# First expert layer of a gated two-block model: gates multiplied into the relu, experts summed in PSUM

**Profile.** The page is one execution under the profiler, slowest core; times in us unless marked ns, Lnnn a source line. Parts: engine busy times, 40 slices in busy tenths (PEclk is TensorE's granted clock), DMA queues, the critical chain, the costliest instruction groups (busy, mean ns, idle before and its releaser), DMA issues.

```text
span 174.0 us, 3571 instructions
## 1 busy us (share of the span) xinstructions
PE 128.0 (74%) x1279; PEld 95.0 (55%) x1279; DVE 131.8 (76%) x408; ACT 73.8 (42%) x177; POOL 84.3 (48%) x79
## 2 busy tenths in 40 slices
PE   0397949993698528923391537879999899999991
PEld 0275736371475416712270434657788687878860
DVE  1788985989547997597979789967979966845552
ACT  3038236494276682363123211533454345343421
POOL 4553543658525394458809429930220799900000
PEclk9999999999569985895558555999999999999999
DMA  5999900000000000000000004724445356465301
GB/s 156 344 433 433 390 8 4 0 0 0 4 2 0 0 0 4 0 2 2 0 0 0 4 0 181 301 121 181 187 157 208 147 222 245 181 237 225 148 0 60
DMA packets 4963, 19.94 MB, mean 115 GB/s; under 512 B 554, under 2 KB 1066, under 8 KB 4434
## 3 DMA queue, kind: packets, MB, share of 16 engines
q1 hardware_dynamic: 4946, 19.72, 28.7%
HBM read 7.66 MB, written 0.52 MB: 47 GB/s over the span
## 4 chain that ended last, share of the span: by engine, by line
DVE 42%; PE 39%; ACT 6%; DMA 4%; issue 4%; POOL 3%; DVEq 0%; SPq 0%; POOLq 0%; ACTq 0%
DVE z L915 10%; PE bank L582 5%; PE bank L583 5%; PE bank L584 5%; PE bank L597 3%; DMA tile_weights<-w_split 3%; DVE stats L900 3%; DVE hidden_lo L1055 2%; DVE hidden_lo L1213 2%; DVE w L236 2%; PE bank L798 2%; PE bank L799 2%; PE bank L829 2%; POOL x_res L359 2%; PE bank L842 2%
## 5 line engine op out<-in xcount | busy, mean ns | idle before, releaser
L236 POOL TENSOR_SCALAR w<-slot_row,pos 128x512 f16<-128x512 f16 (+1 forms) x18 | 26.3, 1480 | 9.3 <-DVE pos L1156 9.3
L359 POOL TENSOR_TENSOR x_res<-x_res,expert_out 128x512 f32<-128x512 f32 x16 | 20.9, 1307 | 17.4 <-ACT expert_out L473 13.9
L1213 DVE SCALAR_TENSOR_TENSOR hidden_lo<-bank,hidden_hi 128x512 f16<-128x512 f32 x22 | 15.1, 688 | 11.8 <-ACT hidden_hi L555 11.7
L555 ACT ACTIVATE hidden_hi<-bank 128x512 f16<-128x512 f32 x22 | 13.1, 597 | 22.5 <-PE bank L817 22.5
L337 POOL TENSOR_TENSOR w_split<-w,w_split 128x512 f16<-128x512 f32 x16 | 18.5, 1177 | 7.6 <-ACT w_split L412 7.6
L915 DVE TENSOR_SCALAR z<-x_res,mean_var,rstd 128x128 f32<-128x128 f32 x32 | 20.2, 702 | 1.4 <-POOL rstd L328 1.4
L597 PE MATMUL bank<-early,z 128*128 128x128 f32 x32 | 8.4, 414 | 16.1 <-DVE z L915 16.0
L582 PE MATMUL bank<-sorted_hi,tile_weights 128*128 128x128 f16 x88 | 19.3, 219 | 0.9 <-DVE sorted_lo L1176 0.8
L817 PE MATMUL bank<-tile_is_expert,b_hi_lo 128*128 128x128 f16 x88 | 19.3, 219 | 0.0
L584 PE MATMUL bank<-sorted_hi,tile_weights 128*128 128x128 f16 x88 | 19.3, 219 | 0.0
L583 PE MATMUL bank<-sorted_lo,tile_weights 128*128 128x128 f16 x88 | 19.3, 219 | 0.0
(11 more groups left out here) (188 smaller groups left out, 416.2 us busy)
## 6 DMA issues: line engine op xcount, KB each, us to landing
tile_weights<-w_split SPq DMA_DIRECT2D x22, 512.0 KB, 3.0
w<-in_w_dram SPq DMA_DIRECT2D x2, 2048.0 KB, 15.7
w<-in_w_dram SPq DMA_DIRECT2D x1, 1024.0 KB, 7.4
attn_weights<-in_attn_dram SPq DMA_DIRECT2D x1, 1024.0 KB, 9.3
x_res<-in_x_dram SPq DMA_DIRECT2D x2, 256.0 KB, 3.7
early<-in_early_dram SPq DMA_DIRECT2D x1, 384.0 KB, 4.4
out_dram<-x_res SPq DMA_DIRECT2D x1, 256.0 KB, 2.0
out_dram<-x_res SPq DMA_DIRECT2D x2, 128.0 KB, 1.7
```

Of the source, the lines that this page charges most:

```text
L236: return eng.tensor_scalar(G[:, t, a:b], iotas[:, a:b], pos[:, t:t + 1], None, ALU.is_equal)
L359: pool.tensor_tensor(half(x, b), half(x, b), yg[:, u % 3, :].rearrange("p (k d) -> p k d", k=K), ALU.add).then_inc(s("x2"), 1)
L1213: v.scalar_tensor_tensor(hl[:, t % 2, :], h1_bank[t % 2][:, :], 0.0, hh[:, t % 2, :], ALU.max, ALU.subtract).then_inc(s("h1_lo"), 1)
```

**Timings so far.**

| | us |
|---|---|
| median of 3 runs | 174.56 (174.2 to 175.0) |
| the profiled execution's own time | 175.74 |
| its span in the profile | 174.0 |
| TensorE busy in the span | 128.0 |
| VectorE busy | 131.8 |
| ScalarE busy | 73.8 |
| GpSimd busy | 84.3 |

**Computes.**

```python
def _L0_ffn_ref(x, router_w, w1, w2):
    x_flat = x.reshape(-1, C)
    probs = jax.nn.softmax(x_flat @ router_w.T, axis=-1)
    weights, indices = jax.lax.top_k(probs, TOP_K)
    hidden = jax.nn.relu(jnp.einsum('nc,ecf->nef', x_flat, w1))
    out_all = jnp.einsum('nef,efc->nec', hidden, w2)
    sel = jnp.take_along_axis(out_all, indices[:, :, None], axis=1)
    return jnp.sum(sel * weights[:, :, None], axis=1).reshape(B, T, C)

x = x + jnp.tanh(g_xattn[0]) * _L0_xattn_ref(_layernorm(x), ctx_768, ...)
x = x + jnp.tanh(g_ffn[0])   * _L0_ffn_ref(_layernorm(x), ...)
x = x + jnp.tanh(g_xattn[1]) * _L1_xattn_ref(_layernorm(x), ctx_768, ...)
x = x + jnp.tanh(g_ffn[1])   * _L1_ffn_ref(_layernorm(x), ...)
```

**Patch.** The gates are written by VectorE into zero-padded columns, transposed by TensorE to one row per expert, and split into f16 high and low rows. For each unit a matmul with a one-hot column repeated (`esel`) spreads that expert's gate row over all 128 partitions into a PSUM bank. ScalarE evicts relu in f32 into one of eight buffers, VectorE multiplies it in place with the spread gate, ScalarE makes the f16 high part, GpSimd the low part. Down products of a half's eight experts accumulate in one PSUM bank, and VectorE adds that to the residual once per half. Spreads are issued two units ahead of the downs, ups six ahead. The extra casts of the last layer's weights on ScalarE move from between the units to behind them. The diff (the pieces of the issue order shortened):

```diff
+        NW, NHS = 4, 8
+        hS = wt[...].bitcast(F32).rearrange("p (u n) -> p u n", u=NHS)
-        hh = sb("hidden_hi", [P, 3, 512], F16)
-        hl = sb("hidden_lo", [P, 3, 512], F16)
-        yg = sb("expert_out", [P, 3, 512])
+        hh = sb("hidden_hi", [P, 4, 512], F16)
+        hl = sb("hidden_lo", [P, 4, 512], F16)
+        NH = 4
+        gw = sb("gate_columns", [P, B, K, P])
+        gTh = sb("gate_rows", [P, B, N], F16)
+        esel = sb("expert_rows", [P, X], F16)
-        h0_bank, y0_bank = (bank[2], bank[3], bank[6]), (bank[4], bank[5], bank[7])
+        h0_bank, g0_bank, y0_bank, gateT_bank = (bank[2], bank[3]), (bank[4], bank[5]), (bank[6], bank[7]), bank[0]
# GpSimd
-            def collect(u):
-                pool.wait_ge(s("y_gated_act" if gated_on_act(u) else "y_gated_dve"), gated_count(u))
-                pool.tensor_tensor(half(x, b), half(x, b), yg[:, u % 3, :]..., ALU.add).then_inc(s("x2"), 1)
+            def hidden0_lo(u):
+                pool.wait_ge(s("h_hi"), u + 1)
+                if u >= NH:
+                    pool.wait_ge(s("y_ps"), u - NH + 1)
+                pool.tensor_tensor(hl[:, u % NH, :], hS[:, u % NHS, :], hh[:, u % NH, :], ALU.subtract).then_inc(s("h_lo"), 1)
             for u in range(2 * X):
-                collect(u)
-                if u == 0:
-                    rstd(1, 1)
-                    w1_lo(6)
-                if u == X:
+                hidden0_lo(u)
+                if u == X + 1:
                     rstd(2, 0)
# ScalarE
-            def hidden0(u):
-                act.wait_ge(s("h_ps"), u + 1)
-                a.activation(hh[:, u % 3, :], h0_bank[u % 3][:, :], ACT.Relu).then_inc(s("h_hi"), 1)
-            def gated(u):
-                act.wait_ge(s("y_ps"), u + 1)
-                for k in range(K):
-                    last = a.activation(yg[:, u % 3, k * D:(k + 1) * D], y0_bank[u % 3][...], ACT.Copy, scale=gt[:, b * K + k, e:e + 1])
+            def relu0(u):
+                act.wait_ge(s("h_ps"), u + 1)
+                if u >= NHS:
+                    act.wait_ge(s("h_lo"), u - NHS + 1)
+                a.activation(hS[:, u % NHS, :], h0_bank[u % 2][:, :], ACT.Relu).then_inc(s("relu"), 1)
+            def hidden0_hi(u):
+                act.wait_ge(s("h_gated"), u + 1)
+                if u >= NH:
+                    act.wait_ge(s("y_ps"), u - NH + 1)
+                a.copy(hh[:, u % NH, :], hS[:, u % NHS, :]).then_inc(s("h_hi"), 1)
+            def gate_rows_hi(b):
+                act.wait_ge(s("gateT_ps"), b + 1)
+                a.copy(gTh[:, b, :], gateT_bank[:, :]).then_inc(s("gateT_hi"), 1)
# TensorE
+            def spread_gate(u):
+                pe.wait_ge(s("gateT"), b + 1)
+                if u >= 2:
+                    pe.wait_ge(s("h_gated"), u - 1)
+                mm(g0_bank[u % 2][:, :], esel[:, e:e + 1].to_broadcast([P, P]), gTh[:, b, :], start=True, stop=True).then_inc(s("gate_ps"), 1)
             def down0(u):
                 pe.wait_ge(s("h_lo"), u + 1)
-                if u >= 3:
-                    y_taken(u - 3)
                 for k in range(K):
-                    last = mm3(y0_bank[u % 3][...], hh[:, u % 3, ...], hl[:, u % 3, ...], ...)
+                    last = mm3(y0_bank[b][...], hh[:, u % NH, ...], hl[:, u % NH, ...], ..., start=e == 0 and k == 0, stop=e == X - 1)
+            for u in range(2, AHEAD):
+                up0(u)
+            gate_rows(0)
+            spread_gate(0)
+            spread_gate(1)
             for u in range(2 * X):
-                if u + 2 < 2 * X:
-                    up0(u + 2)
-                if u == X + 5:
+                if u == X + 4:
                     scores1(0)
                 down0(u)
-                if u == 3:
+                if u == 0:
                     transpose_z(1, 1)
+                if u == 2:
+                    logits(1, 1)
                 if u == 5:
-                    logits(1, 1)
-                if u == X + 3:
+                    gate_rows(1)
+                if u + 2 < 2 * X:
+                    spread_gate(u + 2)
+                if u + AHEAD < 2 * X:
+                    up0(u + AHEAD)
+                if u == X + 2:
                     transpose_z(2, 0)
             scores1(1)
# VectorE
-            def lo0(u):
-                v.scalar_tensor_tensor(hl[:, u % 3, :], h0_bank[u % 3][:, :], 0.0, hh[:, u % 3, :], ALU.max, ALU.subtract)
+            def gate_rows_lo(b):
+                dve.wait_ge(s("gateT_hi"), b + 1)
+                v.tensor_tensor(gTh[32:32 + X, b, :], gateT_bank[32:32 + X, :], gTh[32:32 + X, b, :], ALU.subtract).then_inc(s("gateT"), 1)
             def gated(u):
+                dve.wait_ge(s("gate_ps"), u + 1)
+                dve.wait_ge(s("relu"), u + 1)
+                v.tensor_tensor(hS[:, u % NHS, :], g0_bank[u % 2][:, :], hS[:, u % NHS, :], ALU.mult).then_inc(s("h_gated"), 1)
+            def second_out(b):
+                dve.wait_ge(s("y_ps"), (b + 1) * X)
+                v.tensor_tensor(half(x, b), y0_bank[b][...], half(x, b), ALU.add).then_inc(s("x2"), 1)
             for u in range(2 * X):
+                if u == 0:
+                    apply(1, 1)
+                if u == 5:
+                    gate_rows_lo(1)
                 if u + 2 < 2 * X:
-                    lo0(u + 2)
-                if not gated_on_act(u):
-                    gated(u)
+                    gated(u + 2)
...
                 if u == X:
-                    dve.wait_ge(s("x2"), X)
+                    second_out(0)
                     stats(2, 0)
...
             probs1_lo(0)
-            dve.wait_ge(s("x2"), 2 * X)
+            second_out(1)
             stats(2, 1)
```

More of the change, by code:

```diff
@@ L136, in gated_blocks_kernel @@
         w1s = sb("w1_split", [P, X, 2, 2, F1], F16)
-        NW = 4
+        NW, NHS = 4, 8
         wt = sb("tile_weights", [P, NW, 2, 2, F1], F16)
+        hS = wt[:, :, :, :, :].rearrange("p a b c n -> p (a b c n)").bitcast(F32).rearrange("p (u n) -> p u n", u=NHS)
         rth = sb("router_hi", [P, 2 * X], F16)
@@ L269, in last_user @@
             return next((j for j in range(i - 1, -1, -1) if which(j) == which(i)), None)
[L271 to L278, removed]
+        W1_EARLY = 6
+        AHEAD = 6
         @block.sync
@@ L315, in _ @@
             pool.memset(ones16[:, :], 1.0).then_inc(s("ones"), 1)
+            pool.memset(gw[:, :, :, :], 0.0).then_inc(s("gate_zero"), 1)
             pool.memset(b12s[:, :], 0.0).then_inc(s("b12_zero"), 1)
@@ L348, in _ @@
             rstd(1, 0)
-            for i in range(0, 6):
+            for i in range(W1_EARLY):
                 w1_lo(i)
-            def collect(u):
-                b = u // X
-                pool.wait_ge(s("y_gated_act" if gated_on_act(u) else "y_gated_dve"), gated_count(u))
-                if u:
-                    pool.wait_ge(s("x2"), u)
-                pool.tensor_tensor(half(x, b), half(x, b), yg[:, u % 3, :].rearrange("p (k d) -> p k d", k=K), ALU.add).then_inc(s("x2"), 1)
-            for u in range(2 * X):
-                collect(u)
-                if u == 0:
-                    rstd(1, 1)
-                    w1_lo(6)
-                if u == X:
+                if i == W1_EARLY - 1:
+                    rstd(1, 1)
+            def hidden0_lo(u):
[3 more added lines that the diff above has]
+                pool.tensor_tensor(hl[:, u % NH, :], hS[:, u % NHS, :], hh[:, u % NH, :], ALU.subtract).then_inc(s("h_lo"), 1)
+            for u in range(2 * X):
+                hidden0_lo(u)
+                if u == X + 1:
                     rstd(2, 0)
@@ L458, in _ @@
             lexp(0, 0)
-            def hidden0(u):
+            def relu0(u):
                 act.wait_ge(s("h_ps"), u + 1)
-                if u >= 3:
-                    act.wait_ge(s("y_ps"), u - 2)
-                a.activation(hh[:, u % 3, :], h0_bank[u % 3][:, :], ACT.Relu).then_inc(s("h_hi"), 1)
-            def gated(u):
-                e, b = u % X, u // X
-                act.wait_ge(s("y_ps"), u + 1)
-                if u >= 3:
-                    act.wait_ge(s("x2"), u - 2)
-                act.wait_ge(s("gates_made"), b + 1)
-                for k in range(K):
-                    last = a.activation(yg[:, u % 3, k * D:(k + 1) * D], y0_bank[u % 3][:, k * D:(k + 1) * D], ACT.Copy, scale=gt[:, b * K + k, e:e + 1])
-                last.then_inc(s("y_gated_act"), 1)
+                if u >= NHS:
[9 more added lines that the diff above has]
+                a.copy(gTh[:, b, :], gateT_bank[:, :]).then_inc(s("gateT_hi"), 1)
             def exp1(q):
@@ L487, in z_hi @@
                 a.copy(half(zh, b), half(z, b)).then_inc(s("z_hi"), 1)
-            hidden0(0)
+            relu0(0)
             w1_hi(4)
-            hidden0(1)
+            relu0(1)
             act.wait_ge(s("vo1_ps"), 1)
             a.activation(vo1h[:, :, :, :].rearrange("p b g d -> p (b g d)"), bank[7][:, :], ACT.Copy, scale=tg[:, 1:2]).then_inc(s("vo1_hi"), 1)
+            relu0(2)
```

(109 more changed lines are left out.)

**Estimate beforehand.** No one engine bounds the units; the end is set by when the second half's experts reach the residual, then a serial chain. 4.5 + 2 + 3 - 4 = 5.5 us, rounded to 5 slower: 179.5 us, range 173 to 186.

**After the run.** The edit cost 5.3% of the run time.

The changed kernel takes 183.27 us (median of 4 runs, 182.73 to 184.53) against 174.38 us before (173.3 to 175.0 in the same runs): ratio 1.0527, 95% interval 1.0445 to 1.0609, so 8.9 us slower. The profiled execution is one of the quicker ones after (182.74 us) and was one of the slower ones before (175.74 us), so the two traces show 6.8 us of the 8.9.

What follows compares the result with a forecast made beforehand.

Steps and rivals of the forecast that it cites:

- Spreads on TensorE: Among the units on TensorE: sixteen added spreads of 512 columns cost 3.4 to 6.9 us, taken as 4.5 us.
- The longer way from spread to down: Each unit's turn, at least 3.3 us, is delayed by VectorE's routing and normalization and GpSimd's rstd wait: 2 us added.
- A later start: At the layer's start, work ahead of the first down delays it some 6 us; early ups return half, leaving 3 us.
- 4 us given back behind the last down: Behind the last down, dropping the gating of products and GpSimd's adds shortens a tail of about 5 us by 4 us.
- The way to the other side: Early ups and PSUM sums remove TensorE's bank and buffer waits; layer ends some 4 us earlier, 170.5 us; faster: chance 0.20.

**Why the prediction was right in direction and short in size.**

The prediction said 179.5 us (range 173 to 186) and slower by 5; the kernel took 183.27 us, slower by 8.9. The direction was right. Of the causes, the longer way to a down was named, but the largest term was the spreads' own time on TensorE, and that was the smaller part. Its sum came as near as it did partly by luck: the spreads were put 2 to 3 us too high and the time given back at the end 2 us too high, and these two nearly cancel.

**The main cause.** A unit is one expert on one half of the tokens, and its up and its down are its two products on TensorE. VectorE takes the statistics of the experts' sums 7.0 us later in the first half (66.69 against 59.67 us) and 6.9 us later in the second (86.70 against 79.80), and the serial chain behind them is as long as before. They are late mainly because the downs and the residual adds wait for work that stands ahead of theirs in an engine's order of issue, and only in small part because TensorE has more to do. With every matmul kept and only the order of issue changed (the first half's gate rows ahead of ups 2 to 5, the second half's one unit later, residual adds first) the kernel took 176.32 us, 7.0 us less. In its trace the second half's statistics start 7.0 us earlier (79.67) and the normalization multiply behind them ends 6.5 earlier, being itself 1.7 shorter (1.94 us against 3.66); without that an estimated 2 us of the slowdown would remain. With the spreads cut to 8 columns and all waits kept it took 181.69 us, 1.6 less and hardly clear of noise; with the spreads and the waits for them taken out, 175.60 us, 7.7 less. These savings overlap, since each shortens the same waits, and are not to be added up.

Two moments of TensorE are used below: the first down of the layer and the end of its last one. In the kernel before, the first matmul of the first down, the last matmul of the last down and the matmul behind it:

```profile
35.77 0.22 PE L582 MATMUL bank<-w_hi,hidden_hi 128*128 128x128 f16 x1
...
73.56 0.22 PE L584 MATMUL bank<-w_hi,hidden_lo 128*128 128x128 f16 x1
73.62 0.27 PE L582 MATMUL bank<-kq_hi,zT_hi 128*128 128x256 f16 x1
```

and in the kernel after:

```profile
43.53 0.23 PE L585 MATMUL bank<-w_hi,hidden_hi 128*128 128x128 f16 x1 [2.45 <-POOL hidden_lo L358]
...
82.27 0.31 PE L587 MATMUL bank<-w_hi,hidden_lo 128*128 128x128 f16 x1
82.38 0.42 PE L585 MATMUL bank<-kq_hi,zT_hi 128*128 128x256 f16 x1
```

Term by term:

- **Spreads on TensorE, put at 4.5 us.** Too large. Spreads of 8 columns instead of 512 gave 1.6 us, as TensorE idled anyway before eight of the sixteen downs (10.1 us for GpSimd's low part between 36 and 88 us). Its granted clock was lower in parts of that run (0.66 against 0.83 from 70 to 80 us), which may hide some of the cost.
- **The longer way from spread to down, put at 2 us of delays by routing, normalization and GpSimd's reciprocal root (rstd).** Right in kind and too small. At full clock the turn was worked out as 1.8 us a unit, and the trace has downs 1.7 to 2.1 us apart (47.49, 49.20, 51.22, 53.28, 54.95 us) against 1.3 before (51.73, 53.04, 54.36). But the prediction took the second half's gates as a mere delay on VectorE. In the changed kernel TensorE itself stops for them, 2.3 us, with two downs of the first half still to come, and VectorE puts those gates' low part ahead of unit 7's multiply. Without the second half's gate rows the kernel took 178.42 us, 4.9 us less: leaving out these gate rows alone gave back more than the whole term.
- **A later start, put at 6 us of which 3 stay.** In the traces the first down starts 7.8 us later, at 43.53 us against 35.77 in the kernel before. With the gate rows issued ahead of the ups it came 2.8 us earlier, and so did the transposes of the second half's normalized tokens behind it; 1.8 us of this were left at both statistics. The time of that run has no interval, so the 3 us are neither confirmed nor refuted.
- **4 us given back behind the last down.** This is the step that failed most plainly. The way from the end of the last down to the statistics was about 6.2 us before (73.6 to 79.80; the prediction read about 5) and is 4.3 after (82.4 to 86.70), so 1.9 us came back. One add for eight in each half did shorten it, but the add was placed in VectorE's queue behind the second softmax's shift and the low part of the transposed probabilities, and these are done only 3.6 us after the last down. With the adds moved ahead the kernel took 179.32 us, 4.0 us less, though there too the normalization multiply was 1.7 us shorter.
- **The way to the other side** was that TensorE would stay at the full clock with the bank waits gone. The clock did rise (0.92 and 1.00 from 45 to 60 and 60 to 70 us, against 0.81 and 0.72), and the layer still ended later, as TensorE waited.

The Trainium skill, GPSIMD Engine Reference, section Engine selection, advises VectorE rather than GpSimd for elementwise work and puts GpSimd at about half the speed with two inputs. Here the trace agrees in direction: the low part took 1157 ns on GpSimd and 686 ns in its old form on VectorE (there with one operand in PSUM), 1.7 times. That half microsecond sits in every unit's turn; no run put the low part back on VectorE.

What stays open: how the 7 us divide among the positions in the queues, since the second half's gate rows were not moved alone; what the longer turn costs by itself, since spreads three units ahead were not tried; and how much of each gain goes with the granted clock, which differed between the runs. The traces also cover only 6.8 of the 8.9 us.

**What to carry to other kernels.**

When a step is moved to an idle engine, count the hand-offs that it adds to the loop's turn and compare the turn, divided by the units in flight, with the busiest engine's time per unit: here an estimated 1.8 against 1.5 us. Ups six units ahead and eight buffers did not make up for spreads that went only two ahead; more was not tried. Then look, for each instruction that the path needs, at what stands ahead of it in its engine's queue: a side task for the next half that waits, put in front of the last units of this half, can cost its whole wait. Here an order that moved such work and left nothing out gave back 7.0 us. Busy times that hardly change while the kernel slows (VectorE 131.8 and 131.4 us, ScalarE 73.8 and 72.8, GpSimd 84.3 and 83.6, TensorE 128.0 and 132.3) are a sign to look for such a ring of waits.

**What the runs showed of the hardware that was not expected.**

The normalization's multiply (128x128 f32 on VectorE, four per half) took between 328 and 1294 ns in the changed kernel. The four of the second half there (min, median, max in ns, then first and last start in us):

```profile
L934 DVE TENSOR_SCALAR z<-x_res,mean_var,rstd x4: 335/1184/1190, 89.7 to 93.0; 128x128 f32<-128x128 f32 x4
```

and with the residual adds ahead in VectorE's queue:

```profile
L934 DVE TENSOR_SCALAR z<-x_res,mean_var,rstd x4: 334/336/1175, 88.1 to 89.7; 128x128 f32<-128x128 f32 x4
```

In the first, GpSimd ran three subtractions of 128x512 from 89.25 to 93.03 us, beside all but one of them; in the second its three ended at 89.22, beside the first alone. The four together took 3.66 us and 1.94 us, so this run gained 1.7 us where the multiply no longer stood beside GpSimd's weight split. This too is an effect of the order: three more VectorE steps now stand between the statistics and the multiply, which starts 5.3 us behind the statistics instead of 3.0, when most of GpSimd's work is over. The statistics came 3.9 us earlier and the end of the multiply 3.3 (90.06 against 93.37 us). No run moved GpSimd's work alone. The Trainium skill, Perfetto Trace Analysis, section Optimizing Scalar/DVE Operations, says that GpSimd and VectorE share an SBUF read port that certain VectorE operations hold alone. The traces agree that the two don't overlap freely here: a multiply beside GpSimd took up to 1190 ns, about as long as one GpSimd subtraction (three in 3.78 us).
